# Mamba skip term: added by VectorE to the weighed states of one n, in place of TensorE transposes into the accumulating bank

### What is the reference?

```python
def step(state, inp):
    d_t, b_t, c_t, u_t = inp
    dA = jnp.exp(d_t[..., None] * A)
    state = dA * state + (d_t * u_t)[..., None] * b_t[:, None, :]
    y_t = jnp.einsum('bdn,bn->bd', state, c_t)      # sum over the 16 states n
    return (state, y_t)
...
y = ys.transpose(1, 2, 0) + D[None, :, None] * xc   # the skip term
y = y * jax.nn.silu(z)
out = jnp.einsum('bdl,ed->ble', y, W_out) + b_out
```

### What does the change do?

TensorE's four transposes of D*u are gone, with their wait for ScalarE, and the first sum of a chunk opens the bank (`start=True`). VectorE adds D*u to the n = 0 part of the weighed states, in two additions of 128x256, one for each half of the tokens, at slots 3, 11, 19 and 27 of each group; TensorE's first two sums of a chunk wait for these additions instead of for the weighing. ScalarE's product for chunk 0 moves from slot 2 to slot 0.

```diff
-        ACT_SKIP, DVE_Y = (2, 4, 6, 13), (10, 18, 26, 2)
+        ACT_SKIP, DVE_SKIP, DVE_Y = (0, 4, 6, 13), (3, 11, 19, 27), (10, 18, 26, 2)
...
-                    if m % 8 == 0:
-                        if k:
-
-                            pe.wait_ge(gated, k)
-
-                        pe.wait_ge(skip_scaled, k + 1)
-                        for tau in range(QT):
-                            last = nc.tensor.matmul(tile_of(y[:], tau), tile_of(ud[:, k % 2], tau), ident[:], start=(tau == 0), stop=False,
-                                                    is_transpose=True)
-                        last.then_inc(skip_added, 1)
-
-                    if s + 1 < SLOTS * NG:
+                    if m % 8 == 0 and k:
+
+                        pe.wait_ge(gated, k)
+
+                    if m % 8 < 2:
+                        pe.wait_ge(skip_added, 2 * k + half + 1)
+                    elif s + 1 < SLOTS * NG:
                         pe.wait_ge(weighed, s + 1)
                     else:
                         pe.wait_ge(weighed_last, 1)
                     for n in range(QN):
                         for b in range(2):
                             last = nc.tensor.matmul(tile_of(y[:], 2 * half + b), h[:, s % H_RING, b, n], ident[:],
-                                                    start=False, stop=(m % 8 == 7 and n == QN - 1 and b == 1), is_transpose=True)
+                                                    start=(m % 8 == 0 and n == 0 and b == 0), stop=(m % 8 == 7 and n == QN - 1 and b == 1), is_transpose=True)
...
-                            act.wait_ge(skip_added, k - 1)
+                            act.wait_ge(skip_added, 2 * k - 2)
...
                 def scan_piece(j, m):
+                    if m in DVE_SKIP:
+                        c = DVE_SKIP.index(m)
+                        k = 4 * j + c
+                        dve.wait_ge(skip_scaled, k + 1)
+                        for half in range(2):
+                            s = 8 * k + half
+                            dve.wait_ge(weighed, s + 1)
+                            states = h[:, s % H_RING, :, 0, :]
+                            nc.vector.tensor_tensor(states, ud[:, k % 2, half * 2 * P:(half + 1) * 2 * P].rearrange("p (b t) -> p b t", b=2),
+                                                    states, ALU.add).then_inc(skip_added, 1)
```

### What does the profiler show before the change?

How to read it: one execution, slowest core, us unless ns; L and a number is a source line. 1 busy time by engine, 2 the same in 40 slices (tenths; PEclk the granted TensorE clock), 3 DMA queues, 4 the chain that set the end, 5 groups by cost and what they waited for, 6 DMA issues and landing times. The chain is left out here.

```text
span 1076.2 us, 17040 instructions; the slowest of 8 cores (1072.3 to 1076.2 us)
## 1 busy us (share of the span) xinstructions
PE 966.3 (90%) x6734; PEld 728.1 (68%) x6736; DVE 880.2 (82%) x905; ACT 606.3 (56%) x967; POOL 793.1 (74%) x477
## 2 busy tenths in 40 slices
PE   3789999999999999999999999999999895989334
PEld 1367677768776877787778777877788684866212
DVE  3298899889988998989888988898887865667886
ACT  2665676567657656765586558755864611422324
POOL 0387799879978997899799969987999862131621
PEclk9899999999999999999999999999999997999657
DMA  6410160027002600250124013300350034300000
GB/s 146 120 39 1 31 185 13 2 60 215 2 2 59 178 1 8 73 157 1 27 63 148 1 32 91 116 20 3 100 151 11 1 86 142 106 7 2 1 0 19
DMA packets 39869, 65.08 MB, mean 60 GB/s; under 512 B 21616, under 2 KB 28528, under 8 KB 35056
## 3 DMA queue, kind: packets, MB, share of 16 engines
q1 hardware_dynamic: 39792, 64.01, 20.8%
HBM read 60.07 MB, written 3.93 MB: 59 GB/s over the span
## 5 line engine op out<-in xcount | busy, mean ns | idle before, releaser
L1008 POOL TENSOR_TENSOR m_h<-m_h,m_c_b 128x1024 f32<-128x1024 f32 x255 | 597.0, 2364 | 99.7 <-DVE m_h L1103 99.7
L1103 DVE TENSOR_TENSOR_SCAN m_h<-arena,m_bu 128x1024 f32<-128x1024 f32 x256 | 572.0, 2272 | 81.2 <-PE m_bu L493 74.2
L836 ACT ACTIVATE arena<-m_delta,m_a_neg 128x504 f32<-128x504 f32 x512 | 332.8, 706 | 53.0 <-DVE m_h L1103 52.8
L493 PE MATMUL m_bu<-arena,m_duT 64*128 64x256 f32 x2048 | 266.9, 396 | 12.2 <-DVE m_h L1103 11.8
L517 PEld LDWEIGHTS m_y<-m_ident,m_h 128*128 128x128 f32 x2048 | 230.4, 141 | 69.0 <-issue 59.5
L517 PE MATMUL m_y<-m_ident,m_h 128*128 128x128 f32 x2048 | 272.3, 276 | 0.0
L493 PEld LDWEIGHTS m_bu<-arena,m_duT 64*128 64x128 f32 x2048 | 185.9, 188 | 63.3 <-DVE m_h L1103 23.6
L1027 POOL TENSOR_TENSOR arena<-m_ident,m_bT 128x1024 f32<-128x1024 f32 x32 | 60.9, 1905 | 19.3 <-ACT m_bT L905 19.3
L571 PE MATMUL m_bank_q<-m_w_in,m_xg 128*128 128x128 f32 x512 | 63.9, 279 | 2.3 <-DVE m_sz L1140 2.3
L571 PEld LDWEIGHTS m_bank_q<-m_w_in,m_xg 128*128 128x128 f32 x512 | 60.9, 195 | 2.8 <-DVE m_sz L1140 2.5
L658 PE MATMUL m_bank_q<-m_w_out,m_sz 128*128 128x256 f32 x224 | 53.0, 379 | 0.0
(11 more groups left out here) (329 smaller groups left out, 1125.1 us busy)
## 6 DMA issues: line engine op xcount, KB each, us to landing
m_c_b<-c_scr SPq DMA_DIRECT2D x32, 1024.0 KB, 7.2
m_xg<-in_xT SPq DMA_DIRECT2D x32, 128.0 KB, 4.2
m_xtok<-in_x SPq DMA_DIRECT2D x8, 512.0 KB, 8.3
m_cg<-in_cT SPq DMA_DIRECT2D x8, 512.0 KB, 6.5
w_ternary<-m_tern_w SPq DMA_DIRECT2D x8, 256.0 KB, 4.0
t_w<-w_ternary SPq DMA_DIRECT2D x2, 1024.0 KB, 8.4
m_w_in<-in_w_in SPq DMA_DIRECT2D x2, 512.0 KB, 6.8
m_tern_w<-in_w_fc SPq DMA_DIRECT2D x4, 256.0 KB, 4.0
```

What stands on the lines that cost most here:

```text
L493: last = nc.tensor.matmul(out, duT[rows, k % 3, tau, :], diag[rows, (4 * j + nq) % DIAG_RING, tau], start=True, stop=True)
L836: nc.scalar.activation(dA[:, block_no % DA_RING, :, n, :, 1:], by_tile(delta[:, k % DELTA_RING, :])[:, :, :, 1:], ACT.Exp, scale=a_neg[:, ...
L1008: nc.gpsimd.tensor_tensor(h[:, s % H_RING], h[:, s % H_RING], c_b[:, nq].rearrange("p n (h b t) -> p h b n t", h=2, t=P)[:, half], ALU.mul ...
L1103: nc.vector.tensor_tensor_scan(h[:, s % H_RING].rearrange("p b n t -> p (b n t)"), dA[:, block_no % DA_RING, half * 2:half * 2 + 2].rearra ...
```

### How long did it take before?

| | |
|---|---|
| time, median of 3 | 1081.0 us (1077.55 to 1082.21) |
| profiled execution | 1078.29 us; span of its slowest core 1076.2 us |
| spans of the cores | 1072.3 to 1076.2 us |
| granted clock, mean of each core | 0.956 to 0.959 |
| PE busy | 966.3 us, 90% |
| VectorE (DVE) busy | 880.2 us, 82% |
| GpSimd (POOL) busy | 793.1 us, 74% |
| ScalarE (ACT) busy | 606.3 us, 56% |

### Did it help?

Run time went up by 6.8%.

The changed kernel took 1153.9 us (median of 4 runs) against 1080.3 us before. The ratio is 1.068, with a 95% interval of 1.065 to 1.071: 6.8% slower, about 73 us. One of the four runs took 1225.4 us, with the four cores of one die at a granted clock of 0.83 to 0.84, and the ratio leaves it out.

What follows compares the result with a forecast made beforehand. TensorE was taken to bound the scan, coupled with VectorE; of 15.7 us saved by removing transposes, VectorE's additions give back about half, leaving 8 us: 1081 - 8 = 1073 us, range 1064 to 1082 us.

Steps and rivals of the forecast that it cites:

- The price of one addition: On VectorE, one 128x256 addition was to take 0.39 us, so 0.78 us per chunk and 25 us in all.
- VectorE has some 11% to spare: In the scan, VectorE was to fit the additions on average, delays giving back about half of the 15.7 us.
- TensorE sets the pace: In the scan, four transposes fewer per chunk were to save 0.49 us of TensorE's stream, 15.7 us over 32 chunks.
- GpSimd has finished the states: Before the additions, GpSimd's weighed states (done 476.07 us) were to be ready when VectorE's gate ended at 478.68 us.
- The strongest way to the other side: In the scan loop, VectorE bounds most chunks: 25 us exposed in about half, half the saving lost, 1085 us.

### Why was the prediction wrong?

The forecast was 1073 us, 0.7% faster; measured were 1153.9 us, 6.8% slower.

- **The price of one addition: 0.39 us, 25 us in all.** This step failed and decided the result. The figure came from an addition of the same shape, but that one had an input in PSUM, and so had the gate and the scan: the rows looked at had no VectorE instruction with two SBUF inputs beside a working GpSimd. The added ones have both inputs in SBUF. They took 1287 ns in the mean, 79.9 us in all: 410 to 417 ns where no GpSimd instruction ran, 430 to 5350 ns where one did. With the additions reading PSUM for one input and no other operand moved, each took 405 to 423 ns and the kernel 1091.2 us: **the main cause of the slowdown is that VectorE was kept waiting by GpSimd while both of its inputs were in SBUF, worth 56 to 63 of the 73 us** (below: the exclusion). With 56 such additions put beside the transposes of the kernel before, for which TensorE did not wait, each took 1230 ns in the mean and the kernel 1168.1 us, so TensorE's new wait is not the cause. The Trainium skill states this exclusion, in "SBUF — State Buffer", section "Who interferes with whom": a VectorE instruction with two SBUF inputs contends with a GpSimd instruction that reads SBUF, since the second input comes through a read interface that the two share, and one with at most one SBUF input, outside VectorE's two-port modes, does not. The runs agree on both halves: 1287 ns in the mean against 405 to 423 ns. The same page of the Trainium skill, in its section "Summary: rules for kernel authors", has the second of the two to issue blocked until the first finishes. For 35 of the 38 additions that met GpSimd the trace agrees; the other 3 waited for later GpSimd instructions too, the longest for 5350 ns, more than two of GpSimd's 2.34 us weighings, so the wait is not bounded by one instruction.

- **VectorE has some 11% to spare, so the additions fit and give back 7.7 us.** The size was wrong even without the exclusion. VectorE's idle time lies largely in waits of a loop in which scans wait for TensorE's inputs and the inputs for scans. The additions at 0.41 us each, 26 us in sum, cost 16.8 us of kernel time (1091.2 us with them, 1074.4 us without additions and transposes), about two thirds. In the kernel with them TensorE's first sum waits for both additions of a chunk, and stood idle 13.0 us for it, so the 16.8 us hold that wait too.

- **TensorE sets the pace, so the transposes are worth 15.7 us of its stream.** The direction was right and the size too large. With the transposes gone and no additions the kernel took 1074.4 us, 4 to 5 us less than before; the scan itself ended 6 us earlier in the mean of the cores, and part of that was lost behind it. The weight loads' wait for VectorE's scans rose by 8 us (23.2 to 31.4 us). A stretch in which PE is shown 99.5% busy has its matmul ends modelled, and weight loads waited underneath: those 23.2 us over the scan before were the sign that VectorE shares the bound.

- **GpSimd has finished the states, so VectorE should find them ready.** It was true of the semaphore: VectorE showed no idle time before the additions (0.0 us). But GpSimd had gone on to its next products, and they are what held the additions. The trace of the kernel before has it at the very place of the forecast, where VectorE's gate ended at 478.68 us:

```profile
477.26 1.90 POOL L1027 TENSOR_TENSOR arena<-m_ident,m_bT 128x1024 f32<-128x1024 f32 x1
...
479.12 4.69 POOL L1008 TENSOR_TENSOR m_h<-m_h,m_c_b 128x1024 f32<-128x1024 f32 x2
```

The question asked was whether the producer was done; the one that mattered was what it did meanwhile.

- **The strongest way to the other side: VectorE bounds most chunks locally, 1085 us.** It had the right side, and with additions of 0.41 us each 1091.2 us was measured. All outcomes slower by over 0.5% had been given a chance of 0.16, and the exclusion was not among their reasons.

In sum: removing the transposes gave -4 to -5 us, the additions at their own length +17 us, the exclusion +56 to 63 us; together 68 to 76 us, against the 73 us measured. These are differences between neighbouring kernels of one chain, so they must add up; the sum divides the loss and is no second proof of it.

### What carries over to other kernels?

Before moving an elementwise step to VectorE, count its SBUF inputs and look at what GpSimd does at that moment. In a kernel where GpSimd works about 70% of the time, an addition with one input in PSUM took 0.41 us and the same with both in SBUF 1.29 us in the mean. A duration borrowed from another row must match in where the operands lie, not only in shape. And where two engines hand buffers back and forth, the idle share of one is no room: additions of 26 us cost 17 us although VectorE had 11% idle.

### What did the runs show of the hardware that was not expected?

The exclusion falls almost wholly on VectorE here: an addition of 0.41 us was stretched up to 5.35 us, while GpSimd's weighings stayed at 2.36 us in the median in all kernels, and a GpSimd instruction that followed such an addition took about 0.2 us longer. An addition can also be held across several GpSimd instructions that follow each other closely (start us, us):

```profile
626.26 4.66 POOL L1003 TENSOR_TENSOR m_h<-m_h,m_c_b 128x1024 f32<-128x1024 f32 x2
...
627.08 5.68 DVE L1139 TENSOR_TENSOR m_h<-m_skip,m_h 128x256 f32<-128x256 f32 x2
630.88 1.26 POOL L1011 TENSOR_TENSOR m_du<-m_delta,m_u 128x512 f32<-128x512 f32 x1
```

The first of these two took 5350 ns and ended only after `m_du` did at 632.14 us; the second then took the rest. In the pair at 371.53 us, by contrast, the first got through between two GpSimd instructions, as 35 of 38 did. What decides this was not tried.

The granted clock was lower in the two kernels with long additions: 0.956 to 0.959 on the profiled cores before and 0.955 to 0.959 with the additions reading PSUM, but 0.942 to 0.952 in the changed kernel and 0.912 to 0.943 with the additions beside the transposes. Cause and effect were not separated.
